# A graph layer and a mixture of experts on one core: twelve expert tiles planned early, weights halved from step 28, rows of x on ScalarE

**Profile.** How to read it: one execution, slowest core, us unless ns; L and a number is a source line. 1 busy time by engine, 2 the same in 40 slices (tenths; PEclk the granted TensorE clock), 3 DMA queues, 4 the chain that set the end, 5 groups by cost and what they waited for, 6 DMA issues and landing times.

```text
span 957.7 us, 22396 instructions
## 1 busy us (share of the span) xinstructions
PE 813.1 (85%) x8296; PEld 552.5 (58%) x8296; DVE 709.2 (74%) x1512; ACT 542.1 (57%) x841; POOL 263.9 (28%) x301
## 2 busy tenths in 40 slices
PE   3559999999997868999868899998999891899980
PEld 2448888888886644454435444453443330788870
DVE  5879999999997468877746877878783125477773
ACT  2358888888886633456353345543456761566650
POOL 3420000000000750033036344145004413277661
PEclk9899999999999989999979999999999995899995
DMA  9203464464462237999900001001000000222215
GB/s 323 121 1 144 151 244 179 152 249 173 156 255 55 50 85 210 152 152 152 158 26 1 2 30 35 7 2 32 4 2 8 18 12 12 63 75 71 74 54 214
DMA packets 57636, 93.51 MB, mean 98 GB/s; under 512 B 4748, under 2 KB 49000, under 8 KB 53690
## 3 DMA queue, kind: packets, MB, share of 16 engines
q1 hardware_dynamic: 53754, 85.20, 33.4%
q0 software_dynamic: 3776, 6.88, 2.1%
HBM read 63.60 MB, written 24.27 MB: 92 GB/s over the span
## 4 chain that ended last, share of the span: by engine, by line
PE 38%; DVE 25%; issue 13%; SPq 10%; DMA 6%; POOL 4%; ACT 3%; DVEq 0%; POOLq 0%; ACTq 0%
SPq L472 8%; PE ps L1678 7%; PE ps L1524 7%; PE ps L1506 6%; DVE U L964 6%; DVE tmp L957 5%; PE ps L1535 5%; DVE cm L1069 4%; DMA half_bytes<-in_w 4%; PE ps L1469 4%; PE ps L1690 3%; POOL half_bytes L532 2%; POOL tmp L528 2%; PE ps L1394 1%; ACT half_bytes L741 1%
## 5 line engine op out<-in xcount | busy, mean ns | idle before, releaser
L772 ACT ACTIVATE tmp<-ps 128x1024 f32<-128x1024 f32 (+1 forms) x182 | 180.4, 993 | 192.0 <-PE ps L1506 160.6
L1069 DVE TENSOR_REDUCE cm<-ps 128x2 f32<-128x512 f32 (+1 forms) x364 | 222.6, 663 | 80.7 <-PE ps L1469 67.8
L1394 PE MATMUL ps<-half_bytes 128*128 128x256 f16 x1014 | 139.2, 274 | 1.4 <-DVE half_bytes L929 1.4
L1407 PE MATMUL ps<-Qs,U 128*128 128x257 f16 x676 | 132.6, 276 | 5.2 <-DVE U L964 3.5
L1524 PE MATMUL ps<-tmp,V 128*32 128x256 f32 (+1 forms) x1456 | 115.5, 389 | 17.1 <-ACT tmp L772 13.0
L1409 PE MATMUL ps<-Qs,U 128*128 128x129 f16 x676 | 123.4, 222 | 0.0
L693 ACT ACTIVATE tmp<-ps 128x512 f32<-128x512 f32 x169 | 101.0, 597 | 33.4 <-PE ps L1394 32.7
L1469 PE MATMUL ps<-Ks,Qs 128*128 128x256 f16 (+1 forms) x728 | 111.6, 274 | 8.6 <-DVE cm L1069 5.3
L957 DVE SCALAR_TENSOR_TENSOR tmp<-adj_bytes,tmp 128x512 f32<-128x512 int32 x169 | 116.0, 686 | 3.5 <-ACT tmp L693 2.8
L1506 PE MATMUL ps<-Qs,Ks 128*128 128x512 f16 (+1 forms) x364 | 112.6, 383 | 5.2 <-DVE U L1103 4.0
L964 DVE TENSOR_TENSOR U<-tmp,U 128x512 f16<-128x512 f32 x169 | 115.9, 686 | 0.1
(11 more groups left out here) (163 smaller groups left out, 1059.8 us busy)
## 6 DMA issues: line engine op xcount, KB each, us to landing
adj_bytes<-in_adj SPq DMA_DIRECT2D x26, 1664.0 KB, 10.1
slot_rows<-blank SPq DMA_DIRECT2D x6, 2405.0 KB, 42.0
half_bytes<-in_w SPq DMA_DIRECT2D x3, 1536.0 KB, 10.0
Qs<-slot_rows SPq DMA_DIRECT2D x33, 130.0 KB, 2.2
adj_bytes<-in_rope SPq DMA_DIRECT2D x1, 3328.0 KB, 11.8
Qs<-half_bytes SPq DMA_DIRECT2D x24, 64.0 KB, 2.0
slot_outs<-Qs POOLq DMA_INDIRECT x66, 2.6
X<-in_x SPq DMA_DIRECT2D x2, 512.0 KB, 7.5
```

The source lines that it names most:

```text
L772: act.activation(dst, pair, ACT.Exp, scale=SCALE).then_inc(e_ready, 1)
L1069: dve.tensor_reduce(cm[:, t, 2 * g:2 * g + 2, j:j + 1].rearrange("p h j -> p (h j)"), row_bank(a_seen)[:, 0:2 * keys].rearrange("p (h k) - ...
L1394: ins = pe.matmul(ps[:, m % GRING, w * BT:(w + 1) * BT], qa[:, 0, jt * P:(jt + 1) * P], ka[:, 1, i * BT:(i + 1) * BT], start=(k == 0), sto ...
L1407: pe.matmul(bank[:, 0:HW16], Gh[m % GRING][:, at:at + P], H16[:, 2 * j + w, :], start=(j == 0 and w == 0), stop=False, skip_group_check=True)
```

**Timings so far.**

| what | value |
|---|---|
| time, median of 3 runs | 960.25 us (957.27 to 960.41) |
| profiled execution, its own time | 959.5 us |
| its span in the profile | 957.7 us |
| TensorE matmul busy | 813.1 us, 85% |
| VectorE busy | 709.2 us, 74% |
| ScalarE busy | 542.1 us, 57% |
| GpSimd busy | 263.9 us, 28% |
| 0 to 60 us: TensorE, VectorE, ScalarE busy | 29.4, 46.0, 20.4 us |
| 800 to 830 us: TensorE, VectorE, ScalarE busy | 13.5, 12.8, 7.8 us |
| 830 to 860 us: TensorE, VectorE, ScalarE busy | 29.5, 21.7, 18.9 us |

**Reference program.**

```python
def reference(x, adj, ...):            # x: 3327 x 128, adj: 3327 x 3327
    x = x + gnn(layernorm(x), adj)     # cosine attention masked by adj
    return x + ffn(layernorm(x)[None])[0]

def ffn(x):                            # C 128, 4 query heads, 2 key heads of 32
    h = rmsnorm(x, ln1_w)
    q, k, v = rope(h @ wq.T), rope(h @ wk.T), h @ wv.T
    x = x + causal_attention(q, k, v) @ wo.T
    flat = rmsnorm(x, ln2_w)
    probs = softmax(flat @ router_w.T)             # 8 experts
    tp, ti = top_k(probs, 2); tp = tp / (sum(tp) + 1e-9)
    for e in range(8):                             # hidden size 341
        hh = silu(flat @ w1[e].T) * (flat @ w3[e].T)
        out = out + weights[:, e:e + 1] * (hh @ w2[e].T)
    return x + out
```

**Patch.** The number of full tiles of each expert among the rows of the first twelve blocks is counted and planned in step 174 (`early_counts`, `early_plan`); the first twelve tiles of the plan are full tiles of those rows. They are loaded as soon as those rows are scattered. The last block's output projection and router chain stand in the instruction streams between the first expert tiles, with a PSUM bank of their own (`last_rows`), and the other 21 tiles are planned after tile 2. The router's choice is made on unscaled logits, and the exponentials are taken later. The expert weights are halved from step 28 instead of 20. The rows H1 of the first stage are normalised by ScalarE (`h_rows`) instead of VectorE (`normalized`).

```diff
+BELOW = -1.0e30
 ROW = 2 * C + 4
 SLOT_TILES = 33
...
-        WEIGHTS_FROM = 20
+        WEIGHTS_FROM = 28
...
+        COUNTED = group_start(LATER - 1) + chosen_at(LATER - 1) + 5
+
+        def last_rows():
+            return ps[:, 6, :]
...
                              ).then_inc(s_in[k], 16)
+            sp.wait_ge(early_ready, 1)
+            sp.wait_ge(scattered, 16 * 4 * LAST)
+            for s in range(EARLY):
+                load_slots(s)
             sp.wait_ge(plan_ready, 1)
             sp.wait_ge(scattered, 16 * 4 * NB)
-            for s in range(SLOT_TILES):
+            for s in range(EARLY, SLOT_TILES):
                 load_slots(s)
             for k in range(RESULTS):
...
                     routing_along(n)
-            normal_values(LAST)
-            place_rows(LATER)
-            f_scaled(LATER, LAST)
-            f_halves(LATER, LAST)
-            x_add(LATER, LAST)
-            for t in range(2 * LAST, NT):
-                scatter_rows(LATER, t)
-
-            for s in range(SLOT_TILES):
+            def scatter_results(s):
+
                 pool.wait_ge(y_scaled, s + 1)
                 for t in range(2):
                     pool.indirect_dma_start(slot_outs, bass.IndirectOffsetOnAxis(Si[:, s % SLOTS_AHEAD, t, C:C + 1], 0),
                                             Y[s % RESULTS][:, t, :], None,
                                             bounds_check=2 * TP - 1, oob_is_err=False).then_inc(y_out[s % RESULTS], 16)
+            place_rows(LATER)
+            f_scaled(LATER, LAST)
+            f_halves(LATER, LAST)
+            x_add(LATER, LAST)
+            scatter_results(0)
+            scatter_results(1)
+            for t in range(2 * LAST, NT):
+                scatter_rows(LATER, t)
+            for s in range(2, SLOT_TILES):
+                scatter_results(s)
 
 
         @block.scalar
...
+            def h_rows(i):
+                act.wait_ge(x_scaled, part_of(i) + 1)
+                for t in range(2 * i, 2 * i + 2):
+                    ins = act.activation(H1[:, t, :], X1[:, t, :], ACT.Identity, scale=stat[:, 3, t:t + 1],
+                                         bias=stat[:, 6, t:t + 1])
+                ins.then_inc(norm_ready, 1)
+
...
-            for k, (t0, t1) in enumerate(X_PARTS[0:2]):
-                roots(k + 1, 0, t0, t1)
+            roots(1, 0, *X_PARTS[0])
+            h_rows(0)
+            h_rows(1)
+            roots(2, 0, *X_PARTS[1])
...
                     turned_copy(i + 1)
+                if i + 2 < NB:
+                    h_rows(i + 2)
                 for k in range(2, len(X_PARTS)):
...
             out_copy(LAST)
-            load_table(ACT.Sqrt)
-            roots(XR + 3 + LATER, 1, 2 * GROUPS[LATER][0], NT)
-            load_table(ACT.Exp)
-            likely(LATER)
             load_table(ACT.Silu)
...
             slots_turned(3)
             gated_highs(1)
+            load_table(ACT.Sqrt)
+            roots(XR + 3 + LATER, 1, 2 * GROUPS[LATER][0], NT)
+            load_table(ACT.Exp)
+            likely(LATER)
+            load_table(ACT.Silu)
             for s in range(SLOT_TILES):
...
-
-            def normalized(i):
-                for t in range(2):
-                    ins = layernormed(H1[:, 2 * i + t, :], i, t, RSTD)
-                ins.then_inc(norm_ready, 1)
+                dve.scalar_tensor_tensor(out=stat[:, 6, t0:t1], in0=MEAN[:, t0:t1], scalar=-1.0, in1=RSTD[:, t0:t1],
+                                         op0=ALU.mult, op1=ALU.mult).then_inc(x_scaled, 1)
 
...
-                link(dve.tensor_tensor(LG[:, 2 * b:2 * b + 2, :],
-                                       row_bank(a_seen)[:, 0:2 * NE].rearrange("p (t e) -> p t e", t=2),
-                                       rows(RSTD[:, 2 * b:2 * b + 2], NE), ALU.mult))
+                bank = row_bank(a_seen) if b < LAST else last_rows()
+                link(dve.tensor_copy(LG[:, 2 * b:2 * b + 2, :], bank[:, 0:2 * NE].rearrange("p (t e) -> p t e", t=2)))
...
-                dve.wait_ge(act_step, g + 1)
-                link(dve.tensor_reduce(tot[:, t0:t1], r[1], X, ALU.add))
-                link(dve.reciprocal(tot[:, t0:t1], tot[:, t0:t1]))
-                link(dve.tensor_tensor(r[1], r[1], rows(tot[:, t0:t1], NE), ALU.mult))
-                first_largest(r[1], r[0], top1[:, t0:t1], at1[:, t0:t1], t1 - t0)
+                link(dve.tensor_reduce(big[:, t0:t1], LG[:, t0:t1, :], X, ALU.max))
+                link(dve.tensor_tensor(r[0], LG[:, t0:t1, :], rows(big[:, t0:t1], NE), ALU.subtract))
+                marked(r[0], r[1], at1[:, t0:t1], t1 - t0)
...
+            def scaled_logits(g):
+                t0, t1 = tiles_of(g)
+                dve.tensor_tensor(R[4][:, t0:t1, :], R[0][:, t0:t1, :], rows(RSTD[:, t0:t1], NE),
+                                  ALU.mult).then_inc(gate_ready, 1)
...
+                dve.wait_ge(act_step, g + 1)
+                link(dve.tensor_reduce(tot[:, t0:t1], R[4][:, t0:t1, :], X, ALU.add))
+                link(dve.tensor_tensor(R[2][:, t0:t1, :], R[4][:, t0:t1, :], R[3][:, t0:t1, :], ALU.mult))
+                link(dve.tensor_reduce(top2[:, t0:t1], R[2][:, t0:t1, :], X, ALU.add))
+                link(dve.reciprocal(top1[:, t0:t1], tot[:, t0:t1]))
+                link(dve.tensor_tensor(top2[:, t0:t1], top2[:, t0:t1], top1[:, t0:t1], ALU.mult))
...
+            def early_plan():
 
                 nonlocal a_seen
...
+                link(dve.memset(used[:, :], 0.0))
                 dve.wait_ge(a_ready, a_seen + 1)
-                link(dve.tensor_tensor(steps_of, row_bank(a_seen)[0:1, 0:NE].unsqueeze(2).to_broadcast([1, NE, NB]),
+                link(dve.tensor_tensor(full_of, row_bank(a_seen)[0:1, 0:NE].unsqueeze(2).to_broadcast([1, NE, LAST]),
+                                       steps[:, 1:NB].unsqueeze(1).to_broadcast([1, NE, LAST]), ALU.is_ge))
...
+                dve.sem_inc(rows_read, 1)
+                a_seen += 1
+                link(dve.tensor_reduce(tiles, full_of, X, ALU.add))
+                link(dve.tensor_scalar(jump, tiles, -float(BT), float(TP), ALU.mult, ALU.add))
+                tiles_upto()
+                plan_tiles(0, EARLY)
+                link(dve.tensor_copy(plan[0:1, 1, 0:EARLY], late[:, 0:EARLY]))
+                dve.sem_inc(early_ready, 1)
...
+            def plan_counts():
+
+                nonlocal a_seen
...
+                    if n == COUNTED:
+                        early_plan()
             for t in range(2):
                 inverse_sums(LAST, t)
+                normal_last(t)
             add_output(LAST)
             out_moments(LAST)
             mean_squares(LATER)
-            weighted_turn(LAST)
-            inverse_roots(LATER)
-            keep_logits(LAST)
-            shifted_logits(LATER)
-            first_choice(LATER)
-            second_choice(LATER)
-            shares(LATER)
-            slots_of(LATER)
-            slot_plan()
 
             def gate(s):
                 dve.wait_ge(silu_done, s + 1)
...
-            for s in range(2):
-                gate(s)
-                gated_rest(s)
+            gate(0)
+            gated_rest(0)
+            weighted_turn(LAST)
+            gate(1)
+            keep_logits(LAST)
+            first_choice(LATER)
+            gated_rest(1)
+            inverse_roots(LATER)
+            scaled_logits(LATER)
+            second_choice(LATER)
             for s in range(SLOT_TILES):
                 if s + 2 < SLOT_TILES:
                     gate(s + 2)
                 scaled_result(s)
                 if s + 2 < SLOT_TILES:
                     gated_rest(s + 2)
+                if s == 0:
+                    shares(LATER)
+                if s == 1:
+                    slots_of(LATER)
+                    plan_counts()
+                if s == 2:
+                    slot_plan()
...
+            def early_counts():
+
+                nonlocal a_filled
+                pe.wait_ge(chosen_summed, LATER)
+                wait(pe, rows_read, a_filled - 2)
+                pe.matmul(row_bank(a_filled)[:, 0:NE], ones16, chosen_sum[:, 0, :], start=True, stop=True
+                          ).then_inc(a_ready, 1)
+                a_filled += 1
...
                     next_scores(i, k)
-            through_wo(LAST)
-            turn_rows(LAST)
-            route(LAST)
-            ranks(LATER)
-            all_counts()
+                    if n == COUNTED:
+                        early_counts()
 
 
             pe.wait_ge(w_halved, 3 * NE)
-            pe.wait_ge(plan_ready, 1)
+            pe.wait_ge(early_ready, 1)
+            pe.wait_ge(rows_read, a_filled)
+            pe.wait_ge(out_step, LAST)
             W1s, W3s = ([v.rearrange("p (e h) -> p e h", e=NE) for v in pair] for pair in ((W1h, W1l), (W3h, W3l)))
...
                 wait(pe, gated, s - 1)
+                if s == EARLY:
+                    pe.wait_ge(plan_ready, 1)
```

(140 more changed lines are left out.)

14 lines of the change are left out of this document (5 added, 9 removed).

**Predicted.** Bounds: TensorE waiting on small steps after attention, then setting the pace; ScalarE waiting 11.0 us for the third weight array; VectorE busiest in the first 60 us. 960.25 - 16 - 10 - 2 = 932 us, range 922 to 946.

**Outcome.** Change in run time: -2.9%.

| what | before | after |
|---|---|---|
| time, median of 4 runs each | 960.33 us | 931.03 us (930.65 to 934.08) |
| ratio, 95% interval | | 0.9707 (0.9677 to 0.9737) |
| profiled execution, its own time / span | 959.5 / 957.7 us | 931.4 / 929.6 us |
| first matmul of the graph layer | 63.8 | 60.1 |
| first exponential of the attention | 351.5 | 347.8 |

The change makes the kernel 29.3 us faster. Cut at two places of the table, the 28.1 us of span divide into 3.7 us won before the attention begins, 12.1 us inside the attention (437.0 us long before, 424.9 us after) and 12.3 us behind it (169.2 us before, 156.9 us after). The 12.1 us inside the attention are more than the wait of 11.0 us alone: 1.5 us of them are won before its 47th exponential, ahead of any wait for the weights, and 10.5 us behind it.

What follows compares the result with a forecast made beforehand.

Steps and rivals of the forecast that it cites:

- the part behind the attention: From the end of attention through the expert matmuls: 26 us won less 3 and 7 given back, net 16 us.
- Expert matmuls can start 26 us earlier.: End of attention: after the copy of OT only a table load and a copy remain, so experts start near 791.5.
- Given back: 3 for TensorE's work and 7 for stalls.: First expert tiles: the chain's TensorE work costs about 3 us, VectorE's some 50 operations between the tiles' gates stall 7 us.
- way to slower: First tiles stall behind the whole chain at lower TensorE clock, third array still stalls ScalarE: 965 us; slower had chance 0.03.
- The weights bring 10 us; the load is issued about 10 us later and lands in time.: Attention, around step 46: third weight array wanted some 18 us later, load issued about 10 us later; 10 us back.
- Normalising x moves off VectorE; 2 us.: First 60 us: normalising x, 7.8 us on VectorE, moves to ScalarE, which becomes nearly as full; 2 us won.

**Why the sum came out, though two of its terms did not.**

The forecast was 932 us; measured were 931.03 us, from 960.33. The direction and the three places were right, but the terms were off by up to 3.7 us, and it is luck that the errors cancel: the part behind the attention was put at 16 us and brings 12.3, the weights at 10 while the attention is 12.1 us shorter (10.5 of them are the wait, 1.5 are not), the first stage at 2 and brings 3.7.

**The main cause** is two gains of one size. First, a chain of some 50 small operations no longer stands between the attention and the experts: 12.3 us. With this part alone the stretch from the last attention matmul to the end took 157.1 us, with the old tail it took 168.1 to 169.6 us in four traces. Second, ScalarE no longer waits 11.0 us for the third weight array in the middle of the attention: the attention became 12.1 us shorter in the first comparison. From its 47th exponential, the last one before that wait, to its last it took 315.8 us before, 305.3 in the changed kernel and 303.2 with the later weights alone: 10.5 us are the wait. The other 1.5 us were won between the first and the 47th exponential. This stretch takes 117.5 to 120.1 us in the eight traces, in no order that follows a part of the change; why is open. A third gain, 3.7 us, comes from the first stage.

**"Expert matmuls can start 26 us earlier."** Right: counted from the end of the attention, the first expert matmul came at 29.1 us before and comes at 3.8 us now, 25.3 us earlier. A table load (1.28 us), the copy of the turned rows (0.58) and the transposes are what is left.

**"Given back: 3 for TensorE's work and 7 for stalls."** This is the first mis-sized term. From the first expert matmul to the last the changed kernel takes 130.6 us (776.5 to 907.1), the kernel before 117.9 (817.6 to 935.4): 12.7 us given back, not 10. The idle time of TensorE in its timeline sums to 9.6 us up to 812 us. Of this 5.3 us stand behind VectorE (a gate behind the moments 1.23, the counts 0.56 and 1.72, the plan 1.79) and 3.45 us behind ScalarE, whose three table loads (786.91 to 791.51) hold up the next tile. The forecast counted VectorE's operations (53 with 12.3 us of busy time in the kernel before, as it had them) and left these loads out. Some 2 us are the chain's matmuls. A further 3.5 us are expert matmuls at a lower granted clock (four sets of 18 took 1.89, 3.37, 2.11 and 2.76 us instead of 1.17 or 2.14), which the forecast had only in its way to slower: the set of 3.37 us started 2.8 us after the end of the idle 2.76 us, and the clock granted in 796 to 800 us was 0.71 of 2.4 GHz on average, so part of the time 1.2. The kernel before pays 1.5 us of the same at its own start (3.67 us for the first set, granted clock 0.77 from 813 to 830 us) and 0.3 us of idle time. These terms come to 13.3 us, against the 12.7 measured.

Taking only the table loads and their two functions away shortened this part by 2.1 us (156.9 to 154.7), not by the 3.45 that stood behind them: at the next step TensorE then stood idle for 1.83 us, and went on 0.2 us after VectorE had scaled the tile before. The Trainium skill, in "ScalarE: Activation LUTs", section "What ACT_TABLE_LOAD costs", has about 1283 ns for a load and about 1380 ns of draining beside it. The trace agrees with the first (1.28 us each) and shows no such drain here: the load at 786.91 is followed by an activation at 788.21.

**"The weights bring 10 us; the load is issued about 10 us later and lands in time."** The wait did vanish, and this term was nearly right: 10.5 us. The wait was paid nearly in full, and the granted clock fell to 0.76 between 480 and 500 us in the kernel before. Counted from the first exponential, the load was issued 9.3 us later and the array was wanted 18.7 us later, as forecast. What the forecast missed is what sets the wait: six stores of blanks in the same queue ahead of the load. They took 81.2 us to issue, the load went out as they ended, and it landed 25.6 us after its issue, 3.6 us after the last of them. In a set of runs where the stores took 74.5 to 77.1 us, the later weights alone won 3.7 us of the kernel before's 949.8. With one more store, on a chip with slower stores, the kernel before waited 28.4 us and its attention took 453.5 us. The margin of the later weights is finite: in the changed kernel the array landed 6.2 us before it was used, and with one more store on that chip the changed kernel waited 9.1 us and took 939.65 us. So the 29.3 us belong to the first comparison. In the set with the short stores the changed kernel itself did not run. Without its table loads it took 930.1 us there, 19.7 less than the kernel before, and the three parts of the change, each alone, took off 3.7, 5.0 and 10.8 us. Some 2 us of the 19.7 are the table loads left out, so the change is worth about 18 us there (an estimate). With one more store in both kernels it was worth 36.3 us.

**"Normalising x moves off VectorE; 2 us."** The second mis-sized term: 3.7 us at the first matmul of the graph layer, and 3.1 to 4.3 us within each set of runs still there at the first exponential. Alone it gave a ratio of 0.9917 (0.9888 to 0.9945). ScalarE pays 11.3 us for what cost VectorE 7.8, but VectorE set the pace. The forecast had ScalarE become nearly as full as VectorE; it did not: in the first 62 us of the changed kernel ScalarE is busy 33.4 us, VectorE 44.0.

**The way to slower** did not come about. The chain held up the first tiles, but no wait of TensorE was longer than 2.8 us, and TensorE was back to one tile in 3.4 us by 816 us.

**What to carry to other kernels.**

A chain of small dependent steps between two long stages can run inside the second stage, if some of the second stage's work is known without it. Here 12.7 of the 25.3 us won were given back, as idle time behind the chain's operations, as its own matmuls and as matmuls at a lower clock. So order such a chain by which engine has slack, and count table loads among its costs. When an engine waits for a load, look at what stands ahead of that load in its queue: wanting the data later hides such a wait only up to a margin, and slower transfers can use the margin up.

**What the runs showed of the hardware.**

Stores of about 14 MB (6 x 2405 KB) from a blank row of SBUF, repeated, to DRAM took 74.5 to 77.1, 81.2 to 82.7 and (behind one more store) 94.8 to 96.2 us to issue in the three sets of runs, while the blocks of adj landed in a median of 10.0 to 10.1 us in each. The bandwidth in the stretch of the stores, 380 to 440 us, was 162 to 167, 151 to 152 and 135 to 145 GB/s. The unchanged kernel took 949.8, 960.3 and 970.7 us in these sets, in the same order; a queue, a load and a wait stood on its path. Between the first two of these times the traces show where the difference lies: the kernel with the early tiles and the interleaved chain alone, run in the set with the short stores, has the weights and the first stage of the unchanged kernel. It waited 4.0 us and its attention took 426.7 us, against 11.0 and 437.0 us, and its first stage ended within 0.2 us of the other's. For the 970.7 us it is argued from the run with one more store, not shown: no trace of the unchanged kernel exists on that chip.
